# Entry of a feed-forward stage: one pass for the addition and the row maximum, and quantisation scales made in two groups of tiles

### Which function is being tuned?

```python
x = x + long_conv(ctx, ctx, layernorm(x))
x = x + ffn(layernorm(x))
# ffn: two quantised linear layers
xn = layer_norm(z)                                   # z: the input of each linear layer
scale = 127 / clip(max(abs(xn), axis=-1), 1e-5)
xq = clip(round(xn * scale), -128, 127) / scale
y = einsum('bsd,fd->bsf', xq, ternary(w)) + b        # 512 -> 2048, gelu, 2048 -> 512
...
x = x + attention(...); x = x + experts(...)
```

### Which lines change?

The addition and the maximum become one instruction, `tensor_tensor_reduce`, which adds and keeps the maximum of the sum; the loop over tiles is unrolled. The scales are made in two groups: those of tiles 0 to 3 by GpSimd during the entry, with four last steps on VectorE after the last tile; those of tiles 4 to 15 in the feed-forward stage, by VectorE with a power on GpSimd. The inverse is split, turned and copied in the same two groups. The turn of the first group stands ahead of the last quarter of tile 0's matmuls, that of the second at the same place in tile 1.

```diff
 BIAS_ROWS = 96
-
-
-def stage_ffn_entry(k, outT, tern, mean, quant, dequant, b1, b1_parts, b2):
+FIRST_TILES = slice(0, 4)
+OTHER_TILES = slice(4, NT)
+LOWEST = -3.4028234663852886e38
+class TileScales:
+    def __init__(self, stats, sb):
+        self.stats = stats
+        self.mean, self.quant, self.dequant, self.hi, self.lo, self.var, self.tmp, self.rstd = (
+            sb(f"ffn_{n}", [P, NT], F32) for n in ("mean", "quant", "dequant", "hi", "lo", "var", "tmp", "rstd"))
+    def variance(self, link, engine, tiles):
+        mean, var, tmp = self.mean[:, tiles], self.var[:, tiles], self.tmp[:, tiles]
+        part = lambda n: self.stats[:, tiles, n]
+        link(engine.tensor_tensor(mean, part(1), part(4), ALU.add))
+        link(engine.tensor_scalar(mean, mean, 0.5, None, ALU.mult))
+        link(engine.tensor_tensor(tmp, part(1), part(4), ALU.subtract))
+        link(engine.tensor_tensor(tmp, tmp, tmp, ALU.mult))
+        link(engine.tensor_tensor(var, part(2), part(5), ALU.add))
+        link(engine.tensor_scalar(tmp, tmp, 0.25, None, ALU.mult))
+        link(engine.tensor_scalar(var, var, 1.0 / D, None, ALU.mult))
+        link(engine.tensor_tensor(var, var, tmp, ALU.add))
+        link(engine.tensor_scalar(var, var, 1.0 + LN_EPS, LN_EPS * LN_EPS, ALU.mult, ALU.add))
+    def offsets(self, link, engine, tiles):
+        link(engine.tensor_tensor(self.hi[:, tiles], self.hi[:, tiles], self.mean[:, tiles], ALU.subtract))
+        link(engine.tensor_tensor(self.lo[:, tiles], self.mean[:, tiles], self.lo[:, tiles], ALU.subtract))
+    def inverse_root(self, k, pool, tiles):
+        return pool.tensor_tensor(self.rstd[:, tiles], self.var[:, tiles], k.pow_half[:, tiles], ALU.pow)
+    def normalised(self, link, engine, tiles):
+        link(engine.tensor_tensor(self.hi[:, tiles], self.hi[:, tiles], self.rstd[:, tiles], ALU.mult))
+        link(engine.tensor_tensor(self.lo[:, tiles], self.lo[:, tiles], self.rstd[:, tiles], ALU.mult))
+    def quantisers(self, k, link, dve, tiles):
+        link(dve.scalar_tensor_tensor(self.hi[:, tiles], self.hi[:, tiles], ACT_EPS, self.lo[:, tiles], ALU.max, ALU.max))
+        link(dve.reciprocal(self.tmp[:, tiles], self.hi[:, tiles]))
+        link(dve.scalar_tensor_tensor(self.quant[:, tiles], self.tmp[:, tiles], 127.0, self.rstd[:, tiles], ALU.mult, ALU.mult))
+        link(dve.tensor_scalar(self.dequant[:, tiles], self.hi[:, tiles], 1.0 / 127.0, k.small[:, 0:1], ALU.mult, ALU.mult))
+def stage_ffn_entry(k, outT, tern, scales, b1, b1_parts, b2):
...
-            pool.wait_ge(var_ready, 1)
-            pool.tensor_tensor(r1[:, :], var[:, :], k.pow_half[:, :], ALU.pow).then_inc(r_ready, 1)
+            pool.wait_ge(added, FIRST_TILES.stop + 4)
+            pool.wait_ge(seen, 2 * FIRST_TILES.stop)
+            scales.variance(parts, pool, FIRST_TILES)
+            parts(scales.inverse_root(k, pool, FIRST_TILES))
+            scales.offsets(parts, pool, FIRST_TILES)
+            scales.normalised(parts, pool, FIRST_TILES)
+            pool.sem_inc(first_ready, 1)
...
-            with dve.Fori(0, NT // 4) as i:
-                for j in range(4):
-                    t = bass.ds(i * 4 + j, 1)
-                    dve.wait_ge(transposed, i * 4 + (j + 5))
-                    dve.tensor_tensor(k.x[:, t, :], k.x[:, t, :], ps[j][:, :].unsqueeze(1), ALU.add).then_inc(added, 1)
-                    dve.wait_ge(added, i * 4 + (j + 5))
-                    dve.bn_stats(stats[:, t, :], k.x[:, t, :]).then_inc(seen, 1)
-                    dve.tensor_reduce(hi[:, t], k.x[:, t, :], AX.X, ALU.max).then_inc(seen, 1)
-                    dve.tensor_reduce(lo[:, t], k.x[:, t, :], AX.X, ALU.min).then_inc(seen, 1)
-            dve.wait_ge(seen, 3 * NT)
-            mean_var(link, dve, stats, mean[:, :], var[:, :], tmp[:, :], 0.0)
-
-            link(dve.tensor_scalar(var[:, :], var[:, :], 1.0 + LN_EPS, LN_EPS * LN_EPS, ALU.mult, ALU.add))
-            dve.sem_inc(var_ready, 1)
-
-            link(dve.tensor_tensor(hi[:, :], hi[:, :], mean[:, :], ALU.subtract))
-            link(dve.tensor_tensor(lo[:, :], mean[:, :], lo[:, :], ALU.subtract))
-            link(dve.tensor_tensor(hi[:, :], hi[:, :], lo[:, :], ALU.max))
-            dve.wait_ge(r_ready, 1)
-            link(dve.tensor_tensor(hi[:, :], hi[:, :], r1[:, :], ALU.mult))
-            link(dve.tensor_scalar(hi[:, :], hi[:, :], ACT_EPS, None, ALU.max))
-            link(dve.reciprocal(tmp[:, :], hi[:, :]))
-            link(dve.tensor_tensor(tmp[:, :], tmp[:, :], r1[:, :], ALU.mult))
-            link(dve.tensor_scalar(quant[:, :], tmp[:, :], 127.0, None, ALU.mult))
-            link(dve.tensor_scalar(dequant[:, :], hi[:, :], 1.0 / 127.0, k.small[:, 0:1], ALU.mult, ALU.mult))
+            for t in range(NT):
+                dve.wait_ge(transposed, t + 5)
+                dve.tensor_tensor_reduce(k.x[:, t, :], k.x[:, t, :], ps[t % 4][:, :], 1.0, LOWEST, ALU.add, ALU.max,
+                                         scales.hi[:, t:t + 1]).then_inc(added, 1)
+                dve.wait_ge(added, t + 5)
+                dve.bn_stats(scales.stats[:, t, :], k.x[:, t, :]).then_inc(seen, 1)
+                dve.tensor_reduce(scales.lo[:, t:t + 1], k.x[:, t, :], AX.X, ALU.min).then_inc(seen, 1)
+            dve.wait_ge(first_ready, 1)
+            scales.quantisers(k, link, dve, FIRST_TILES)
...
-            def split_inverse():
+            def other_variances():
+                scales.variance(link, dve, OTHER_TILES)
+                dve.sem_inc(others_var, 1)
+                scales.offsets(link, dve, OTHER_TILES)
+
+            def other_quantisers():
+                dve.wait_ge(others_rstd, 1)
+                scales.normalised(link, dve, OTHER_TILES)
+                scales.quantisers(k, link, dve, OTHER_TILES)
+
+            def split_inverse(tiles):
 
                 dve.wait_ge(parts_zeroed, 1)
-                part = lambda n: inverse_parts[:, :, n]
-                link(dve.reciprocal(inverse[:, :], dequant[:, :]))
-                link(dve.tensor_copy(part(0), inverse[:, :]))
-                link(dve.tensor_copy(part(32), inverse[:, :]), wait=False)
-                link(dve.tensor_copy(part(64), inverse[:, :]), wait=False)
-                link(dve.tensor_tensor(inverse[:, :], inverse[:, :], part(0), ALU.subtract))
-                link(dve.tensor_copy(part(1), inverse[:, :]))
-                link(dve.tensor_copy(part(33), inverse[:, :]), wait=False)
-                link(dve.tensor_tensor(inverse[:, :], inverse[:, :], part(1), ALU.subtract))
-                dve.tensor_copy(part(2), inverse[:, :]).then_inc(parts_ready, 1)
+                part = lambda n: inverse_parts[:, tiles, n]
+                whole = inverse[:, tiles]
+                link(dve.reciprocal(whole, dequant[:, tiles]))
+                link(dve.tensor_copy(part(0), whole))
+                link(dve.tensor_copy(part(32), whole), wait=False)
+                link(dve.tensor_copy(part(64), whole), wait=False)
+                link(dve.tensor_tensor(whole, whole, part(0), ALU.subtract))
+                link(dve.tensor_copy(part(1), whole))
+                link(dve.tensor_copy(part(33), whole), wait=False)
+                link(dve.tensor_tensor(whole, whole, part(1), ALU.subtract))
+                dve.tensor_copy(part(2), whole).then_inc(parts_ready, 1)
...
                 if runs(n + 3):
                     quantise_x(n + 3, 1 - p)
                 if known(n) and n == -3:
-                    split_inverse()
+                    split_inverse(FIRST_TILES)
+                    other_variances()
+                if known(n) and n == -1:
+                    other_quantisers()
+                    split_inverse(OTHER_TILES)
...
-            def copy_inverse():
-                act.wait_ge(parts_psum, 1)
-                for g in range(2):
-                    act.activation(inverse_rows[0:BIAS_ROWS, 8 * g:8 * g + 8, :], psQ[g][0:BIAS_ROWS, :, :], ACT.Copy).then_inc(rows_ready, 1)
+            def copy_inverse(group, pieces):
+                act.wait_ge(parts_psum, group + 1)
+                for first, last in pieces:
+                    act.activation(inverse_rows[0:BIAS_ROWS, first:last, :],
+                                   psQ[first // 8][0:BIAS_ROWS, first % 8:first % 8 + last - first, :], ACT.Copy).then_inc(rows_ready, 1)
...
+                if known(n) and n == -1:
+                    copy_inverse(1, ((4, 8), (8, NT)))
                 if runs(n + 3):
                     copy_qaT(n + 3, 1 - p)
                 if known(n) and n == -3:
-                    copy_inverse()
+                    copy_inverse(0, ((0, 4),))
...
+            pool.memset(inverse_parts[:, :, :], 0.0).then_inc(parts_zeroed, 1)
             pool.memset(ahead.rows[:, :], 0.0).then_inc(rows_zeroed, 1)
-            pool.memset(inverse_parts[:, :, :], 0.0).then_inc(parts_zeroed, 1)
...
             add_bias2(0, 0)
+            pool.wait_ge(others_var, 1)
```

(34 more changed lines are left out.)

### What does the profiler show before the change?

How to read it: one execution, slowest core, us unless ns; L and a number is a source line. 1 busy time by engine, 2 the same in 40 slices (tenths; PEclk the granted TensorE clock), 3 DMA queues, 4 the chain that set the end, 5 groups by cost and what they waited for, 6 DMA issues and landing times. The chain is left out here.

```text
span 1253.2 us, 25695 instructions
## 1 busy us (share of the span) xinstructions
PE 1083.3 (86%) x9595; PEld 810.8 (65%) x9691; DVE 914.1 (73%) x1658; ACT 715.5 (57%) x1089; POOL 594.6 (47%) x572
## 2 busy tenths in 40 slices
PE   5799996538999799967899998888988599999995
PEld 4577775514554376736777776578765488888883
DVE  6389998956888798767777778578848455555538
ACT  4475772527888655546877776466434245544430
POOL 1344442324555332325877777431587255555520
PEclk9899998969999999977899998856998899999998
DMA  7483431032333222331222221088588467766789
GB/s 273 164 261 122 159 88 55 1 110 68 131 104 118 86 90 70 102 108 27 52 52 52 52 52 27 1 297 332 152 221 250 151 209 240 243 241 240 231 311 361
DMA packets 77871, 185.03 MB, mean 148 GB/s; under 512 B 10032, under 2 KB 12230, under 8 KB 76860
## 3 DMA queue, kind: packets, MB, share of 16 engines
q1 hardware_dynamic: 61468, 139.92, 32.9%
q0 software_dynamic: 8544, 24.68, 6.6%
q10 hardware_dynamic: 7744, 18.88, 5.0%
HBM read 130.06 MB, written 47.09 MB: 141 GB/s over the span
## 5 line engine op out<-in xcount | busy, mean ns | idle before, releaser
L384 PE MATMUL ps_y<-kv,toep 128*128 128x288 f32 x640 | 158.6, 410 | 6.5 <-DMA toep<-taps_padded 6.2
L384 PEld LDWEIGHTS ps_y<-kv,toep 128*128 128x128 f32 x640 | 122.0, 192 | 42.5 <-DMA toep<-taps_padded 8.5
L1435 POOL TENSOR_TENSOR vw<-at_pf,kw 128x1024 bf16<-128x1024 f32 x64 | 136.4, 2131 | 2.7 <-ACT kw L1492 2.7
L368 POOL TENSOR_TENSOR kv<-kx 128x1024 f32<-128x1024 f32 x32 | 60.6, 1893 | 87.1 <-PE ps_y L384 37.6
L1488 ACT ACTIVATE at_pf<-ps_st 128x1024 f32<-128x1024 f32 x64 | 65.4, 1021 | 55.1 <-PE ps_st L1624 53.1
L2389 POOL DMA_INDIRECT expert_results<-e_yo,target x47 | 69.4, 1477 | 57.0 <-ACT e_yo L2432 57.0
L1542 DVE TENSOR_REDUCE at_negmax<-ps_s 128x4 f32<-128x1024 f32 x64 | 78.4, 1225 | 2.8 <-PE ps_s L1585 0.9
L945 PEld LDWEIGHTS ps_eg<-e_xT,e_w 128*128 128x128 bf16 x1128 | 67.9, 99 | 14.3 <-DVE e_w L2486 1.9
L945 PE MATMUL ps_eg<-e_xT,e_w 128*128 128x128 bf16 x1128 | 71.9, 221 | 3.4 <-DVE e_xT L2493 3.4
L2486 DVE COPY e_w<-expert_weights 128x4096 bf16 x47 | 57.7, 1227 | 23.1 <-issue 23.1
L885 PE MATMUL ps_fH<-w1T,f_qaT 128*128 128x512 bf16 x253 | 64.0, 410 | 10.0 <-ACT f_h L787 8.6
(11 more groups left out here) (433 smaller groups left out, 3188.4 us busy)
## 6 DMA issues: line engine op xcount, KB each, us to landing
e_parts<-down_parts SPq DMA_DIRECT2D x47, 512.0 KB
w_raw<-in_L_ffn_w ACTq DMA_DIRECT2D x32, 512.0 KB, 5.1
toep<-taps_padded SPq DMA_DIRECT2D x32, 256.0 KB, 3.7
f_draw<-in_L_ffn_rw SPq DMA_DIRECT2D x16, 512.0 KB
down_parts<-f_dparts SPq DMA_DIRECT2D x16, 512.0 KB
expert_weights<-expert_results SPq DMA_DIRECT2D x16, 512.0 KB, 10.7
x_res<-in_x SPq DMA_DIRECT2D x4, 1024.0 KB, 12.1
c_in<-in_ctx SPq DMA_DIRECT2D x4, 1024.0 KB
```

What stands on the lines that cost most here:

```text
L368: pool.tensor_tensor(pairs[:, :, :, 0:HD0], x[:, :, 0:HD0].unsqueeze(2).broadcast_to([P, ROWS_N, WIDE, HD0]), partners(x, 0, 1, WIDE), ALU ...
L384: last = pe.matmul(y[:, l * B:(l + 1) * B, :, WIDE - 1:], toep[h % 2][:, (DC - 1 - l + m) * P:(DC - l + m) * P], kv[h % 2][:, m * B:(m + 1 ...
L1435: pool.tensor_tensor(pl[u % 4][:, :, :, :], pf[u % 2][:, :, :, :], ph[u % 4][:, :, :, :], ALU.subtract)\
```

### How fast was the old version?

| what | value |
|---|---|
| median of 3 runs | 1249.91 us (1247.06 to 1256.02) |
| profiled execution | 1255.32 us, its span 1253.2 us |
| VectorE busy over the span | 914.1 us (73%) |
| TensorE busy over the span | 1083.3 us (86%) |
| entry: start of the first and last of the 16 additions | 212.80 and 252.02 us |
| entry: VectorE busy, 225 to 235 us; TensorE in the same stretch | 9.43 of 10 us; 5.87 of 10 us |
| feed-forward stage: first instruction of VectorE | 261.54 us |
| granted TensorE clock, 245 to 255 us; 261.5 to 272 us; 284 to 295 us | 0.56; 0.59; 1.00 |
| GpSimd: last piece of its bias work in the entry | 229.18 us, 1.88 us long |
| GpSimd power of a 128x4 tile, elsewhere | 1017 ns |
| ScalarE read of an accumulator behind GELU | 203 ns |

### What did the forecast say?

VectorE was taken to limit the entry, busy 9.43 of 10 us. Terms of 7.4, 5.4 and 1.6 us sum to 14.4, all serial: 1249.9 - 14.4 = 1235.5, stated as 1236.0 us, range 1230.0 to 1243.5.

### What happened to the run time?

Change in run time: -1.6%.

| | before | after |
|---|---|---|
| median | 1252.97 us (1247.06 to 1258.34, 4 runs) | 1231.38 us (1229.41 to 1233.58, 4 runs) |
| profiled execution, its span | 1255.32, 1253.2 us | 1229.41, 1227.5 us |
| VectorE busy | 914.1 us | 896.5 us |
| first to last of the 16 additions | 39.22 us | 29.51 us |
| last addition to first quantisation | 9.52 us | 3.29 us |

The ratio of after to before is 0.9843, with a 95% interval of 0.9811 to 0.9875. A second comparison on another occasion gave 0.9878 (0.9844 to 0.9911). By these ratios the kernel is 15 to 20 us faster. One of the four executions of the kernel with only the fused pass, told further down, took 1628.58 us at a mean granted clock of 0.64; it is left out of that kernel's figures.

A forecast was written before the change was run, and what follows sets the result against it.

The forecast's parts named there:

- First term: Entry: dropping VectorE's separate maximum saves 0.59 us a tile, less 0.13 for the accumulator read: 0.46 a tile, 7.4 us over 16.
- The way to the other side: Entry: fused instruction at half rate on two float32 sources, near 1.9 us a tile with read; entry loses 10 us, 1253.
- Second term: Entry's end, last minimum to last scale: VectorE's 6.3 us shrink to four short operations, about 0.9 us; gain 5.4 us.
- Third term: Feed-forward start: tile 0 gains 2.6 us, tile 1 loses 1.0, VectorE's extra 6 us fits largely into an 8.9 us wait; net 1.6.

### Why was the prediction right, and which steps of it were not?

**Direction and time.** Forecast were 1236.0 us, in a range of 1230.0 to 1243.5, and a gain of 14.4 us in three terms. Measured were 1231.38 us, and 1233.28 us in a second comparison, and by the ratios gains of 19.7 and 15.2 us. The stages that the change touches give 17.5 us in the traces, 3.1 more than forecast; 3.0 of these are the first term's. The main cause of the gain is the entry stage of the feed-forward network: VectorE has next to nothing to wait for there behind the first two tiles, so each microsecond taken from it ended the stage sooner. From the first addition to the first quantisation the trace shows 48.74 us before and 32.80 us after, 15.9 us of the whole gain. With only the fused pass in the unrolled loop, the kernel took 1241.34 us beside 1252.35; with only the groups and the unrolled loop it took 1243.20.

**First term, the dropped maximum: mechanism right, size too small.** Forecast were 0.46 us a tile and 7.4 us in all, with 0.13 us charged for the read of the accumulator. Measured were 0.70 us a tile and 10.4 us in all (9.71 between first and last addition, 0.68 for the last tile's missing pass). Two things were missed. The read takes 0.08 us but costs 0.01, as it starts before the fused instruction's end and the statistics had to wait for the addition's signal in any case: they start 0.72 us behind the fused instruction and 0.71 us behind a plain addition. And the loop was unrolled. With four passes kept in the unrolled loop the pace went from 2.61 to 2.50 us a tile. 16 times 0.70 would be 11.2 us; the second tile's addition was held up by TensorE, which was still at its lower clock there: its eight matmuls for that tile took 2.02 us, later ones 1.11 us, and the first two additions started 2.67 us apart (2.69 before).

The Trainium skill, VectorE: DVE Perf Modes, section "Two Vector instructions with no wait between them", says that an operation which also writes out its accumulator is two instructions. The trace agrees: 679 ns and a read of 80 ns.

**The way to the other side** was that the fused instruction would need near 1.9 us with its read. It took 679 ns for 128x512 float32 values with one source in PSUM, the same as the plain addition. The reason given for the 1.9 us, half rate, does not make it either: twice the plain addition's 0.68 us, with a read of 0.2 us, is 1.56 us.

**Second term, the stage's end: right.** Forecast was a gain of 5.4 us, as VectorE's seventeen short operations and its wait for GpSimd's power shrink to four short operations. Last addition to first quantisation went from 9.52 to 3.29 us; 0.68 of that is the missing pass of the last tile, which leaves 5.55. GpSimd made the first group between 232.2 and 237.0 us, where 6 us had been allowed, and VectorE asked for it at 245.1 us.

**Third term, the feed-forward stage: the sum right by chance.** Forecast were 2.6 us gained in tile 0 (four transposes set ahead of its last matmuls, so that the copy hides), 1.0 us lost in tile 1 (the other twelve), 1.6 us net. The traces give 3.1 us gained up to tile 0's centring, 1.1 us gained, not lost, up to tile 1's, then 1.1 us lost up to tile 3's and 1.5 us behind that: 1.6 us in sum. Two steps failed, and their errors cancel. The forecast for tile 1 has no term for TensorE's clock. Before, many of its matmuls started 0.43 us apart, and the granted clock over the tile was 0.73; after, twelve of them took 2.75 us, some 0.21 us apart, and the clock was 0.96 in both profiles of the changed kernel. That hid the price of the larger group, which was higher than the 1.0 us of the forecast: 0.83 us of transposes and 0.89 us of waiting for the copies. In the next tile it was the other way round: a clock of 0.85 after and 1.00 before, and 0.95 us lost, most of the 1.1 us lost up to tile 3. What moves the clock is not settled. TensorE stood idle for 10.7 us ahead of the stage instead of 19.8, but behind the same 10.7 us the kernel with the transposes put back behind the matmuls had 0.80 over tile 1. The fused pass alone, still with one group, had 0.85 there behind 16.4 us.

The other step is one that the prediction did not have: the rest of the stage was taken as unchanged, and it takes 1.5 us longer. That is no accident of one trace: from the first to the last addition of the second layer's results the three profiles with one group of scales took 126.9 us each, the four with two groups 128.4 to 129.0. Most of it is the start of each pass of VectorE's loop, where the engine waits 0.66 us for its own next instruction instead of 0.43 (0.94 instead of 0.46 at the first). The loop's body is the same text. The unrolled entry alone leaves the wait at 0.43 us, so it comes with the two groups of scales; why was not tried.

With the transposes of the inverse put back behind the matmuls the first four tiles took 46.96 us instead of 42.60. Of that, 0.7 us is a longer wait of TensorE for the copies in tile 1, and most of the rest goes with a lower clock, whose cause is open. How little the sum means, the kernel with four passes and the two groups shows: the same feed-forward code lost 0.4 us there, where 1.6 us were gained in the first profile of the full change and 1.2 us in the second.

**What came on top.** The first pair of traces differs by 25.7 us of span, 17.5 of which lie in the stages that the change touches. 9.3 us more come from attention: steps of 30.7 us before and 29.0 us after. The kernel before, run once more without a change, had steps of 29.0 us itself and an attention stage 6.7 us shorter (its span was only 1.4 us shorter, as it lost 4.2 us ahead of the first addition), and the kernel with four passes and the new groups had steps of 30.7 us. So the change need not be made for it, and does not bring it by itself. Whether it makes the short steps likelier is open: the three profiles that had the whole new entry (one of them with the turn put back) showed 229.1 to 229.8 us, but the fused pass alone 231.75 and the unchanged kernel 231.71, and the two timed ratios, 19.7 and 15.2 us, lie on either side of 17.5.

### What carries over to other kernels?

Where one engine paces a loop, count its passes over a tile and look for an instruction that does two; the reduction that came with an addition was free here, its read hidden in the wait for the addition. When a chain of short operations over all tiles stands at a stage's end, make the part that the next stage's first tiles need on an idle engine, and let the rest fill the next stage's first long wait: here 6 us of work fitted into 8.9 us. And read a loop with run-time tile numbers as a cost: unrolling it gave 0.11 us a tile.

### What did the runs show of the hardware?

- Steps of a loop can come with a fall of the clock in each, or without. In attention steps with such a fall (0.66 of full clock over 5 us) took 30.7 us, steps without it 29.0; the same kernel showed both, at 0.93 and 0.98 of full clock over the same 150 us. Two traces of one kernel can thus differ by 6.7 us in one stage, with nothing changed. A ledger by stages tells it from the change.
- An addition on VectorE in float32, with one source in SBUF and one in PSUM, takes with a maximum accumulated what it takes without: 679 ns for 128x512. A maximum by itself took 669 ns. The Trainium skill, VectorE: DVE Perf Modes, in its perf-mode tier table, has `tensor_reduce` at 1x only and `tensor_scalar` on float32 in SBUF at 2x; the trace agrees in direction, as a `tensor_scalar` over the same 128x512 float32 values took 0.54 us.
- GpSimd needs about 0.28 us for a linked operation on 128x4 values, 0.20 of it busy, and 1.04 us for the power; VectorE needs 0.21 us for one on 128x12.
